# Loading and turning the first context by columns: four transfers of 128 columns, and the routing inversion moved ahead

### What does this kernel compute?

```python
def _L0_xattn_ref(hidden_states, token_ids, Wg, Wu, Wd):
    B, S, D = (4, 1024, 512)
    E = 4
    ...
    for e in range(E):
        g = jax.nn.silu(jnp.einsum('bsd,fd->bsf', hidden_states, Wg[e]))
        u = jnp.einsum('bsd,fd->bsf', hidden_states, Wu[e])
        y = jnp.einsum('bsf,df->bsd', g * u, Wd[e])
        out = jnp.where((expert_ids == e)[..., None], y, out)
    return out
...
x = x + jnp.tanh(g_xattn[0]) * _L0_xattn_ref(_layernorm(x, axis=-1), itok_BxS_13_99985, ctx_2048, ctx_2048, ctx_2048)
x = x + jnp.tanh(g_ffn[0]) * _L0_ffn_ref(_layernorm(x, axis=-1), L0_ffn_gate_W, L0_ffn_W1, L0_ffn_b1, L0_ffn_W2, L0_ffn_b2)
```

### What was edited?

The first context is loaded by four transfers of 128 columns each (512 bytes of a row at a time) in place of one of whole rows, and each has a semaphore of its own. TensorE's ten warming transposes ahead of the first block go; all four blocks of the first context are turned ahead of `rest_of_ctx(0)` and `invert`, where the fourth was turned behind `invert`. `rest_of_ctx(1)` stays behind `invert`. The list of warming counts is one shorter; 9 and 5 stay where they were.

```diff
-    WARM = (30, 10, 9, 5)
+    WARM = (30, 9, 5)
...
+        first_ctx_here = [sem(f"first_ctx_here{k}") for k in range(KD)]
...
-            for e in range(E):
+            for k in range(KD):
+                sp.dma_start(raw_ctx[:, 0, :, k * P:(k + 1) * P],
+                             ctx[0][:, k * P:(k + 1) * P].rearrange("(m p) d -> p m d", p=P)).then_inc(first_ctx_here[k], 16)
+            for e in range(1, E):
                 if e == AFTER_ROWS:
                     sp.wait_ge(gathered[0], 16)
                 sp.dma_start(raw_ctx[:, e], ctx[e].rearrange("(k p) d -> p k d", p=P)).then_inc(ctx_here[e], 16)
...
-                if k == 0:
+                if e == 0:
+                    pe.wait_ge(first_ctx_here[k], 16)
+                elif k == 0:
                     pe.wait_ge(ctx_here[e], 16)
...
             spread_gates()
-            warm_up(WARM[1])
-            transpose_ctx(0)
-            transpose_ctx(1)
-            transpose_ctx(2)
+            for n in range(4):
+                transpose_ctx(n)
             rest_of_ctx(0)
             pe.wait_ge(slot_hot_done, IDC)
             pe.wait_ge(first_hot_done, 1)
             invert(aT_ps, slot_hot, first_hot, E).then_inc(first_rows_done, 1)
-            transpose_ctx(3)
             rest_of_ctx(1)
...
             pe.wait_ge(tg_done, 1)
+            warm_up(WARM[1], z_ps)
+            transpose_h(0)
             warm_up(WARM[2], z_ps)
-            transpose_h(0)
-            warm_up(WARM[3], z_ps)
```

### What did one profiled run look like?

The page is one execution under the profiler, slowest core; times in us unless marked ns, Lnnn a source line. Parts: engine busy times, 40 slices in busy tenths (PEclk is TensorE's granted clock), DMA queues, the critical chain, the costliest instruction groups (busy, mean ns, idle before and its releaser), DMA issues.

```text
span 274.5 us, 4459 instructions
## 1 busy us (share of the span) xinstructions
PE 266.2 (97%) x1352; PEld 217.4 (79%) x1352; DVE 219.9 (80%) x508; ACT 145.5 (53%) x213; POOL 91.0 (33%) x124
## 2 busy tenths in 40 slices
PE   7899999999999999999999898999999999999995
PEld 7788888887888888878788676888778877888783
DVE  8698978889888889778897569989697986788074
ACT  4744333367677767864466133978158953444120
POOL 5466067556665656453242030031101310000000
PEclk9999999999999999999999999999999999999999
DMA  6880035265666977335941625996099903950004
GB/s 190 293 256 32 2 83 172 89 129 145 124 141 155 218 177 148 78 77 159 287 153 40 203 106 155 302 222 223 6 274 210 263 0 107 281 210 0 2 0 153
DMA packets 45282, 40.25 MB, mean 147 GB/s; under 512 B 25256, under 2 KB 33710, under 8 KB 45260
## 3 DMA queue, kind: packets, MB, share of 16 engines
q1 hardware_dynamic: 42048, 29.83, 42.2%
q0 software_dynamic: 3040, 9.98, 12.5%
q10 hardware_dynamic: 172, 0.15, 0.2%
HBM read 25.52 MB, written 9.19 MB: 126 GB/s over the span
## 4 chain that ended last, share of the span: by engine, by line
PE 82%; DVE 6%; DMA 6%; POOL 2%; ACT 2%; issue 1%; SPq 1%; DVEq 0%; POOLq 0%; ACTq 0%
PE bank L1322 36%; PE bank L1296 11%; PE bank L1297 10%; PE bank L1298 10%; PE bank L1313 3%; DMA raw_ctx<-in_ctx 2%; DMA x_scratch<-x_ring,put_rows 2%; PE bank L1374 2%; DMA x_odd<-x_scratch 1%; PE bank L1519 1%; PE bank L1520 1%; PE bank L1304 1%; PE bank L1489 1%; DVE x_even L980 1%; POOL expo L590 1%
## 5 line engine op out<-in xcount | busy, mean ns | idle before, releaser
L1296 PE MATMUL bank<-w_lo,ctx_hi 128*128 128x512 f32 x80 | 31.6, 395 | 0.0
L1298 PE MATMUL bank<-w_hi,ctx_lo 128*128 128x512 f32 x80 | 31.2, 390 | 0.0
L1297 PE MATMUL bank<-w_hi,ctx_hi 128*128 128x512 f32 x80 | 31.2, 389 | 0.0
L1186 ACT ACTIVATE act<-bank,tables 128x512 f32<-128x512 f32 x16 | 11.0, 688 | 32.3 <-PE bank L1298 30.7
L1179 ACT ACTIVATE w_hi<-w_raw 128x512 fp32r<-128x512 f32 (+3 forms) x22 | 21.0, 977 | 7.4 <-DMA w_raw<-in_L_ffn_W 7.4
L1062 ACT ACTIVATE aT_hi<-bank 128x512 fp32r<-128x512 f32 x18 | 10.8, 598 | 24.3 <-PE bank L1313 24.3
L1296 PE MATMUL bank<-ctx_lo,w_hi 128*128 128x512 f32 x60 | 23.6, 393 | 0.0
L1322 PE MATMUL bank<-ctx_hi,hT_hi 128*128 (+1 forms) x80 | 23.4, 414 | 0.1
L1297 PE MATMUL bank<-ctx_hi,w_hi 128*128 128x512 f32 x60 | 23.4, 390 | 0.0
L546 POOL DMA_INDIRECT x_scratch<-x_ring,put_rows x17 | 21.8, 1280 | 4.9 <-POOL x_ring L545 4.7
L1298 PE MATMUL bank<-ctx_hi,w_lo 128*128 128x512 f32 x60 | 23.4, 390 | 0.0
(11 more groups left out here) (236 smaller groups left out, 633.5 us busy)
## 6 DMA issues: line engine op xcount, KB each, us to landing
raw_ctx<-in_ctx SPq DMA_DIRECT2D x4, 1024.0 KB, 8.4
w_raw<-in_L_ffn_W SPq DMA_DIRECT2D x8, 512.0 KB, 4.8
x_even<-x_scratch SPq DMA_DIRECT2D x8, 257.0 KB, 4.8
w_raw<-in_L_ffn_W SPq DMA_DIRECT2D x8, 256.0 KB, 4.1
w_raw<-in_L_ffn_W SPq DMA_DIRECT2D x4, 448.0 KB, 3.6
out<-x_even SPq DMA_DIRECT2D x7, 256.0 KB, 2.4
w_raw<-in_L_ffn_W SPq DMA_DIRECT2D x4, 384.0 KB, 6.0
x_odd<-x_scratch SPq DMA_DIRECT2D x4, 257.0 KB, 3.4
```

The source lines that it names most:

```text
L1186: sc.activation(act[:, c % 2, :], hid_ps[k % 2][:, :], ACT.Gelu, bias=b1_of(s, c, slice(0, P), chosen[s])).then_inc(gelu_done, 1)
L1296: pe.matmul(dst, s_hi, m_lo, start=first, stop=False)
L1297: pe.matmul(dst, s_hi, m_hi, start=False, stop=False)
L1298: return pe.matmul(dst, s_lo, m_hi, start=False, stop=last)
```

### How fast was the old version?

| what | value |
|---|---|
| time, median of 3 | 275.96 us (274.96 to 276.07) |
| span of the profiled execution | 274.5 us |
| TensorE busy | 266.2 us, 97% of the span |
| VectorE busy | 219.9 us, 80% |
| ScalarE busy | 145.5 us, 53% |
| granted TensorE clock, mean | 1.000 |
| first context issued, landed (chain of waits) | 1.18 us, 7.36 us |
| bytes moved by DMA, 4.0 to 7.4 us | 392 GB/s |
| first gather issued by GpSimd | 11.07 us |
| last turned block of the second and third context out of TensorE | 16.2 us |
| first product of the first tile starts | 18.81 us |

### Did it help?

New time over old: 1.0026, so close to no change.

Over 22 executions each, the kernel before took 275.61 us in the median (274.56 to 277.34) and the changed one 276.27 us (275.52 to 279.87): ratio 1.0026, 95% interval 1.0014 to 1.0039. The change makes the kernel slower by a quarter of a per cent. The ratio leaves out the longest execution, 279.87 us at a mean granted clock of 0.994. The changed kernel's profile has a span of 274.6 us, of an execution of 276.40 us.

What follows compares the result with a forecast made beforehand. TensorE is nearly always busy from the first product on, so only the chain from first context through invert and first gather to that product counts: 275.96 - 1.0 + 0.1 = 275.06, about 275.1 us, range 273.9 to 276.5.

Steps and rivals of the forecast that it cites:

- the ten warming transposes stood in TensorE's idle time, so their removal gives nothing: On TensorE ahead of the first block: taking out the ten warming transposes was claimed to change the time by nothing.
- the invert starts when VectorE's first_hot is ready: At the start: with four blocks turned by about 7.5 us, invert starts at 8.5 us, 1.0 us sooner than 9.54.
- The landings: First context's four transfers, issued from 1.18 us on, land at about 4.1 to 6.5 us; the whole context at 7.4.
- The rival that was named: Pieces share queues with the second context, the fourth lands at 8.4 us, invert 0.4 us later: 276.4 us; no own chance.
- 0.1 us for a gather that meets more transfers: At the first gather: meeting more of the third context's transfer takes back 0.1 us of the 1.0 us gain.
- the transfer that the prediction blamed: The third context's transfer, which the earlier first gather was to meet more of, at a cost of 0.1 us.
- The whole 1.0 us: Gain at the start: invert at 8.5 in place of 9.54 us, with row numbers, gather and low parts following it.
- Nothing behind the first product should return it: After the first product: the gain stays to the end, as each later wait hangs on TensorE's own progress.

### Why was the prediction wrong?

The prediction was 275.1 us, a gain of 0.9 us on the 275.96 us of three executions; measured was a loss of 0.7 us in the median of 22 (275.61 to 276.27 us, ratio 1.0026, interval 1.0014 to 1.0039).

**The step that failed: "the ten warming transposes stood in TensorE's idle time, so their removal gives nothing".** They did stand in idle time, but leaving that time empty has a price, and this is the main cause of the loss as far as the runs can tell. Taken out of the kernel before with nothing else changed, they cost 0.55% (1.0031 to 1.0079): in that trace TensorE idled 2.03 us, and then the transposes took 421 ns each in place of 272 until past 12 us, the invert started at 10.99 us in place of 9.54, and the first product at 21.12 in place of 18.81. With one transfer and the changed order, the kernel took 1.0106 times the time before without them (1.0070 to 1.0142) and 0.9989 times with them (0.9972 to 1.0007). With one transfer their price is shown.

In the changed kernel the same price is smaller and less certain. Put back there, they bring it from 276.58 to 275.75 us on the same chip, to a ratio of 1.0003 (0.9985 to 1.0022) from one of 1.0021 (1.0001 to 1.0042). These 0.8 us are about half of the 1.6 us between forecast and measurement, and they are at the edge of the noise. The other half is a gain that did not come: with the transposes in place, the four transfers were no faster than one, with the fourth block behind the invert (1.0008) or ahead of it (1.0003).

How the missing transposes act in the changed kernel isn't shown. Its trace does have a slow stretch at the start:

```profile
L1380 PE MATMUL bank<-ident,raw_ctx x16: 272/324/476, 5.0 to 7.5; 128*128 128x128 f32 x16
```

Of its first sixteen transposes (ns, least, median, most), those up to about 6.5 us took 421 ns. In this execution it cost nothing, since the invert still started when VectorE was ready, at 8.65 us. In a second trace of the same kernel the transposes took 272 ns from 4.78 us on, and its first product was the later one. What goes with the later first product in the traces is a longer gather: 4.4, 4.7 and 5.0 us in three traces with four transfers and no transposes, 3.9 and 4.0 us in the two with them. Those are few, and why it should be so stays open. In the kernel before, only the first of the ten transposes was slow (402 ns; 273 in the median). The blocks of the changed kernel begin at 5.0 us, so TensorE isn't left idle for 2 us; that this makes its price smaller is an argument, not a measurement. Of its 34 executions six took over 277.1 us, one of them 279.87 us at a mean granted clock of 0.994; of the 106 of the kernel before three did, one of them 279.24 us at 0.992. The long executions aren't all of it, as the shortest of 22 also went from 274.56 to 275.52 us. None of its traces caught one of its long executions.

The Trainium skill, "TensorE: Matmul & The Clock Gate", Part 1, says that the array starts in the half-rate state and that how many matmuls run in it differs from one execution to the next. The traces agree: full rate came at about 5.1 us in the kernel before, at about 6.5 us and before 4.8 us in two traces of the changed one, and past 12 us without the transposes.

**The step that held: the invert starts when VectorE's first_hot is ready.** It was forecast at 8.5 us and came at 8.65, in place of 9.54 us. The landings were forecast at 4.1 to 6.5 us; the first came at 4.0 us, 2.8 us after its issue, and the slowest took 4.3 us, so the last was there by about 7.1 us (7.6 us in the latest of six traces). The 6.5 us had no working: by the rows it went by, four issues 0.41 us apart and 2.9 us each give 5.3 us. The rival that was named, a fourth piece landing at 8.4 us and a late invert, did not happen; that its 276.4 us is close to the measured 276.27 us is luck.

**The term that was mis-sized: 0.1 us for a gather that meets more transfers.** In the profile of the changed kernel the gather, issued 0.90 us sooner, took 4.7 us in place of 3.7, so that of 0.90 us only 0.15 us reached the first product. In a second trace of it, the statistics waited until 15.29 us for a gather issued at 10.25 us, and the first product came at 19.04 us, later than before. With the four transfers alone, transposes and order as before, the gather took 3.9 us and the first product came at 17.94 us; with the transposes put back into the changed kernel it took 4.0 us and the first product came at 18.22 us. Without the third context's 1 MB the changed kernel's gather still took 4.1 us, so the transfer that the prediction blamed isn't all that lengthens it; what does stays open.

The Trainium skill, "DMA: Bandwidth & Descriptors", section "SWDGE vs HWDGE vs iDMA", says that GpSimd's and SyncE's transfers sit in different queues of the same engines, which take turns. That the gather isn't simply last in line fits this: in the kernel before it took 3.7 us without the third context's load as with it.

**The starting point was a late one.** The whole 1.0 us was read from one trace, in which the first context landed at 7.36 us. In the four other traces with one transfer it landed at 6.7 to 7.1 us, and in one of them, the kernel before without the third context's load, the invert started at 9.16 us and the first product at 18.43 us. Against such an execution an invert at 8.65 us is only 0.5 us sooner. That this trace was also the one with the longest wait near 156 us, 1.14 us, made its span long.

**Also left out: later loads move back.** Four issues in place of one put the second context's issue from about 1.6 to 3.3 us. It landed at 10.2 to 11.0 us in the traces with four transfers and at 9.4 to 10.1 us with one (issue plus time to landing), and TensorE waited for it up to 1.08 us.

**"Nothing behind the first product should return it"** failed in the profile by a little: at 50.59 us TensorE waited 0.19 us for VectorE, and a lead of 0.17 us became a lag of 0.13 us, by a chain over GpSimd whose gather issue took 1.29 us in place of 1.03. Near 156 us TensorE waits for rows that go through DRAM, and that wait differs by up to 1.1 us from trace to trace. With the four transfers alone the step held: the first product was 0.87 us sooner and the span 0.9 us shorter than in the kernel before's profile. Yet its median was no shorter, as that profile was among the longer executions.

### What carries over to other kernels?

That a wait is idle doesn't make the filler matmuls in it free to remove: first look at the duration of single matmuls behind it, and take the filler out alone in one run. When a transfer is cut into pieces to start sooner, follow the loads that are issued behind it, and the gathers, up to the engine that is critical. A gain read from one trace is only as large as that execution was typical: compare its span and its landings with others first. And with a spread of 2 us between executions, an early first product in one trace says little: of two kernels here (the changed one without the third load, and the one with the fourth block behind the invert), the profiled execution was the shortest of twelve.

### What did the runs show of the hardware?

- The record of the granted clock can miss a slow stretch. With the transposes taken out of the kernel before, it says 1.00 throughout while each transpose takes 421 ns; in the kernel with one transfer, the new order and no transposes it says 0.50 over the same kind of stretch, with 418 ns at most. Only the durations agree in both.
- Four transfers of 256 KB, 512 bytes of a row at a time, landed 2.8 to 4.8 us after their issues (six traces), while one of 1 MB in the same place took 5.5 to 6.2 us; but each takes an issue of 0.42 to 0.54 us on SyncE.
